# Moving per-unit minima through GpSimd in the last two blocks of a streamed attention, with two reorderings

## The chip, the cores and the metric

One core of a Trainium2 chip runs the whole kernel. The metric is device time in microseconds (us) of that core, from the kernel's start to its end. A core has engines that run side by side and meet only at semaphores: TensorE (matrix products; PE in the profile, PEld for its weight loads), VectorE (DVE), ScalarE (ACT), GpSimd (POOL) and SyncE (SP), which here issues the loads. Matrix products land in PSUM, in eight banks; everything else lies in SBUF, on 128 partitions.

## The reference, cut to what matters

The kernel computes one layer: a cross attention of 128 queries over 12544 context rows, then a gated linear attention, then a mixture of 16 experts. All of the change lies in the cross attention, which takes the first 845 us:

```python
q = _w8a8_linear(x, wq, bq).reshape(B, N, H, D).transpose(0, 2, 1, 3)
k = (cond @ wk.T + bk).reshape(B, L, H, D).transpose(0, 2, 1, 3)
v = (cond @ wv.T + bv).reshape(B, L, H, D).transpose(0, 2, 1, 3)
scores = jnp.einsum('bhnd,bhld->bhnl', q, k) * inv_sqrt_d + mask[:, None]
attn = jax.nn.softmax(scores, axis=-1)
o = jnp.einsum('bhnl,bhld->bhnd', attn, v)
o = o.transpose(0, 2, 1, 3).reshape(B, N, C)
return _w8a8_linear(o, wo, bo)
```

Here N = 128 queries, H = 16 heads of D = 32, C = 512, L = 12544 keys. `_w8a8_linear` rounds its input and its weight to whole numbers between -127 and 127, each row with a scale of its own.

## The kernel before, in words

**Tiling.** The context comes in 25 chunks (256 rows, then 24 of 512). A chunk gives eight groups of projection: k = 0 to 3 are keys of four heads each, k = 4 to 7 are values of 128 rows each. A group is 12 matmuls, since the context and the weights are each split into a high and a low part (c_hi, c_lo; wk_hi, wk_lo; wv_hi, wv_lo) and three of the four products are summed. Groups alternate between two banks (k and v); ScalarE evicts each (lines 779 and 785), and a bank is written again only when its last group has been evicted. Chunks form nine blocks: two chunks in block 0 and in block 8 (384 and 1024 keys: 192 and 256 columns per partition quarter), three in the others (384 columns).

**Units and pairs.** In each block the queries are worked through in 16 units: one group of four heads by 32 queries each. Two units make a pair, p = 0 to 71. For one unit TensorE writes scores for its four heads into four banks; the 128 partitions hold four quarters of 32 queries, each quarter a different quarter of the block's keys (`score`, lines 502 and 508). VectorE then takes score and mask into `prob`, negated, and per head and partition the minimum over the columns and the running minimum, into `nm_raw[:, 0, ...]` (`mask_unit`, line 1019, four times). `combine` (lines 1040 to 1046) joins the four quarters of both units of a pair: three copies bring quarters 1 to 3 to quarter 0, one reduce, three copies bring the result back, into `neg_max`. ScalarE exponentiates (`exponentials`, line 803), VectorE transposes 32 x 32 blocks into `probT` (`turn`, line 1030), and TensorE multiplies with the values for two pairs at a time (`apply`, line 537).

**Order.** Each engine's order is written out by hand. In pair p TensorE does score(2p), one group of projection, score(2p+1), apply in odd pairs, then the pair's other groups. A unit's scores wait for the masks of the unit before, head by head. VectorE does mask(2p), turn(2p-2), mask(2p+1), combine(p), turn(2p-1), then a step of the output weights in early pairs (`wo_step`, pairs 1 to 4). ScalarE does the exponentials of unit 2p-1, evicts the pair's first group, exponentials of two heads of unit 2p, evicts the second group, the other two heads, and evicts the rest. How many groups a pair has is `groups_at`: three in blocks 1 to 6 and in the first two pairs of block 7, then two, one in the last pair of block 7, two, two, one, one, one, one, none, none in block 8.

**Splits.** `SPLITS` says behind which group's eviction ScalarE writes each quarter of a later chunk's c_hi (line 769): behind groups 5, 4, 3 and 2 ahead of the chunk's first group (4, 3, 2, 2 for a block's last chunk). GpSimd follows, c_lo = raw - c_hi (line 935), quarter by quarter. TensorE's first group of a chunk waits for all four quarters of both.

**Between blocks.** `take_drop` (line 1050) takes the change of the running minimum, ScalarE makes a factor of it (808), GpSimd spreads it in four copies (960), TensorE turns it (519), VectorE rescales the sum (1057, 1058) and folds in the block's product (1068).

**Output weights.** `wo_step` 0 is a largest value per row of `wo_nat` and two small operations (lines 999 to 1001), 1 scales it (1077) and spreads the scales (1080), 2 rounds it (1004, 1005), 3 copies the turned scales out of a bank (1087). TensorE turns the rounded weight in pairs 5 and 6 (line 548), ScalarE keeps it (862, 866).

Of the kernel before, what the change touches and what calls it, by code (L numbers as in the profile page):

```python
# [5 lines left out]
ALU = mybir.AluOpType  # L6
# [20 lines left out]
Q = 32  # L27
# [13 lines left out]
COLUMNS = UNITS * HEADS  # L41

# [96 lines left out]
for _c in range(2, NB):  # L139
    for _k in range(CC):  # L140
        _late = block_of(_c) < BLOCKS - 1 and _c == chunks_of(block_of(_c))[-1]
        SPLITS.setdefault(first_group(_c) - (4, 3, 2, 2)[_k] if _late else first_group(_c) - 5 + _k, []).append((_c, _k))
# [39 lines left out]
def perceiver_kernel(nc, x, ctx_first, ctx_rest, mask, wq, bq, wkT, bk, wvT, bv, wo, bo,  # L182
# [3 lines left out]
    with ctx:  # L186
# [148 lines left out]
        max_ready = sem("max_ready")  # L335
        prob_ready = sem("prob_ready")
# [123 lines left out]
        def _(pe):  # L460
# [122 lines left out]
            for p in range(ALL_PAIRS):  # L583
# [18 lines left out]
                if p == WO_STEP + 5:  # L602
# [161 lines left out]
        def _(act):  # L764
# [81 lines left out]
            for p in range(ALL_PAIRS):  # L846
# [13 lines left out]
                if p == WO_STEP + 4:  # L860
# [3 lines left out]
                if p == WO_STEP + 5:  # L864
# [65 lines left out]
        def _(pool):  # L930
            def split(c):
                w = NI * width_of(c)
                for cc in range(CC if c > 1 else CC // 2):
                    pool.wait_ge(ctx_hi_ready, CC * c + cc + 1)
                    nc.gpsimd.tensor_tensor(c_lo[c % 2][:, cc, 0:w], raw[c % 2][:, cc, 0:w],  # L935
                                            c_hi[c % 2][:, cc, 0:w].bitcast(F32), ALU.subtract)\
                      .then_inc(ctx_lo_ready, 1)
# [9 lines left out]
            split(0)  # L947
# [15 lines left out]
            for c in range(1, NB):  # L963
                if c > chunks_of(1)[-1] and c == chunks_of(block_of(c))[0]:
                    spread_factor(block_of(c) - 2)
                split(c)
            for s in range(BLOCKS - 2, BLOCKS):
                spread_factor(s)
# [12 lines left out]
        def _(dve):  # L981
# [42 lines left out]
            def turn(u):  # L1024
# [4 lines left out]
                dve.wait_ge(prob_ready, HEADS * (u + 1))  # L1029
                nc.vector.transpose(probT[:, pair_slot(p), :, 0:tiles_of(s), Q * (u % 2):Q * (u % 2 + 1)],  # L1030
                                    prob[u % PROB_SLOTS][:, :, 0:cols_of(s)]
                                    .rearrange("p r (j a) -> p r j a", a=Q)).then_inc(turned, HEADS)
# [14 lines left out]

            def take_drop(s):
                dve.wait_ge(max_ready, (NI - 1) * PAIRS * (s + 1))
# [20 lines left out]
            def wo_step(n):  # L1070
                scale, inverse = col[:, 40:44], col[:, 44:48]
                if n == 0:
                    dve.wait_ge(wo_landed, 16)
                    scales(scale, inverse, wo_nat[:, :, :], CC)
                elif n == 1:
                    for k in range(CC):
                        nc.vector.tensor_scalar(wo_nat[:, k, :], wo_nat[:, k, :], inverse[:, k:k + 1], ROUND,
                                                ALU.mult, ALU.add)
# [3 lines left out]
                    nc.vector.memset(col[:, 9:10], 0.0).then_inc(wo_scale_ready, 1)  # L1082
                elif n == 2:
                    rounded(wo_q[:, :, :], wo_nat[:, :, :]).then_inc(wo_ready, 1)
                elif n == 3:
# [286 lines left out]
```

## Time and profile before

| | |
|---|---|
| median of three runs | 967.5 us (966.21 to 968.71) |
| the profiled execution | 967.99 us, span 966.3 us |
| PE busy | 918.6 us (95% of the span) |
| DVE busy | 760.3 us (79%) |
| ACT busy | 582.1 us (60%) |
| POOL busy | 211.8 us (22%) |
| cross attention, about | 0 to 845 us |
| blocks 7 and 8, about | 690 to 841 us |

The span is that of the profiled execution, and the time beside it is this same execution's. Busy time adds up all stages; TensorE's matmul ends are modelled, so a busy share near 100% doesn't say that it does useful work all the time. Idle time of an engine counts only where something that sets the end waits for it. The profile names, for each idle stretch, the instruction that ended it.

### The profile page before, as it was taken

The numbers are of one execution on the slowest core, as the hardware profiler recorded it, in microseconds if no ns is written. First come the engines' busy times: TensorE is split into PE (matmuls) and PEld (weight loads), VectorE is DVE, ScalarE is ACT, GpSimd is POOL, SyncE is SP. The second block draws the span as 40 slices with busy tenths as digits, with TensorE's granted clock in tenths as the row PEclk, the third lists the DMA queues.
The fourth block names the chain that finished last, engine by engine and source line by source line (L and its number), as shares of the span: only waits on it lengthen the run. The fifth ranks groups of instructions, "written<-read, shape, count | busy, mean of one in ns | idle before, by whom it ended". The sixth has DMA issues, their size and how long they took to land.

```text
span 966.3 us, 26727 instructions
## 1 busy us (share of the span) xinstructions
PE 918.6 (95%) x10791; PEld 649.2 (67%) x10791; DVE 760.3 (79%) x2022; ACT 582.1 (60%) x1556; POOL 211.8 (22%) x157
## 2 busy tenths in 40 slices
PE   4999999999999999999999999999999999688998
PEld 3766676777677767776777677767766665354886
DVE  7577687778777877787778777877789999856895
ACT  4365666666566656666666666656667555543774
POOL 3112211231123102210221122112211110101697
PEclk9999999999999999999999999999999999698999
DMA  8211211121112111111111111112111101693591
GB/s 221 96 45 45 35 45 45 45 35 45 45 47 34 45 45 50 30 45 45 54 26 45 46 54 26 46 45 57 23 45 46 23 3 27 197 343 114 200 357 43
DMA packets 85645, 69.13 MB, mean 72 GB/s; under 512 B 55425, under 2 KB 75793, under 8 KB 82065
## 3 DMA queue, kind: packets, MB, share of 16 engines
q1 hardware_dynamic: 85136, 67.41, 23.7%
q8 instruction: 85, 1.39, 0.6%
q14 instruction: 40, 0.32, 0.1%
q10 hardware_dynamic: 384, 0.00, 0.0%
HBM read 67.14 MB, written 0.26 MB: 70 GB/s over the span
## 4 chain that ended last, share of the span: by engine, by line
PE 76%; DVE 10%; POOL 4%; ACT 3%; issue 3%; DMA 1%; SPq 1%; POOLq 0%; DVEq 0%; ACTq 0%
PE bank_v L477 14%; PE bank_k L482 13%; PE bank_v L482 11%; PE bank_k L477 11%; PE bank_s L508 9%; PE bank_o L537 8%; DVE prob L1019 3%; POOL expert_lo L976 3%; PE bank_s L730 3%; ACT prob L803 2%; PE bank_t L508 2%; DVE probT L1030 2%; DMA raw<-in_ctx_rest 1%; DVE nm_raw L1040 1%; POOL c_lo L935 1%
## 5 line engine op out<-in xcount | busy, mean ns | idle before, releaser
L803 ACT ACTIVATE prob<-prob,neg_max 128x384 f32<-128x384 f32 (+2 forms) x576 | 330.2, 577 | 243.4 <-DVE neg_max L1046 243.4
L1019 DVE CUSTOM_DVE_ANT_0 prob<-bank_s,mask_sb,neg_max 128x384 f32<-128x384 f32 (+2 forms) x288 | 155.9, 579 | 141.1 <-PE bank_t L508 112.5
L935 POOL TENSOR_TENSOR c_lo<-raw,c_hi 128x512 fp32r<-128x512 f32 (+1 forms) x96 | 123.1, 1286 | 537.1 <-ACT c_hi L769 537.1
L1030 DVE STREAM_TRANSPOSE probT<-prob 128x1536 f32<-128x1536 f32 (+2 forms) x144 | 234.4, 1628 | 3.9 <-ACT prob L803 2.0
L1019 DVE CUSTOM_DVE_ANT_0 prob<-bank_t,mask_sb,neg_max 128x384 f32<-128x384 f32 (+2 forms) x288 | 155.2, 576 | 0.0
L508 PE MATMUL bank_s<-k_ring,q_sb 32*32 32x384 f32 (+1 forms) x2048 | 114.0, 485 | 8.0 <-DVE nm_raw L1019 8.0
L508 PE MATMUL bank_t<-k_ring,q_sb 32*32 32x384 f32 (+1 forms) x2048 | 115.6, 485 | 0.0
L803 ACT ACTIVATION_READ_ACCUMULATOR prob<-prob,neg_max 128x1 f32 x576 | 109.5, 190 | 0.0
L537 PEld LDWEIGHTS bank_o<-probT,v_ring 128*32 128x32 f32 x3200 | 86.1, 112 | 22.5 <-issue 20.4
L537 PE MATMUL bank_o<-probT,v_ring 128*32 128x128 f32 (+1 forms) x3200 | 96.3, 276 | 1.0 <-DVE probT L1030 1.0
L477 PE MATMUL bank_v<-c_hi,wk_hi 128*128 128x512 f32 (+1 forms) x228 | 94.6, 415 | 2.1 <-POOL c_lo L935 1.7
L482 PE MATMUL bank_k<-wv_hi,c_hi 128*128 128x512 f32 x224 | 91.9, 410 | 0.1
L477 PE MATMUL bank_v<-c_lo,wk_hi 128*128 128x512 f32 (+1 forms) x228 | 89.8, 394 | 0.0
L477 PE MATMUL bank_v<-c_hi,wk_lo 128*128 128x512 f32 (+1 forms) x228 | 89.4, 392 | 0.0
L477 PE MATMUL bank_k<-c_hi,wk_hi 128*128 128x512 f32 (+1 forms) x172 | 69.7, 406 | 19.2 <-DVE c_lo L1104 11.6
L482 PE MATMUL bank_k<-wv_lo,c_hi 128*128 128x512 f32 x224 | 87.6, 391 | 0.0
L482 PE MATMUL bank_k<-wv_hi,c_lo 128*128 128x512 f32 x224 | 87.2, 389 | 0.0
L482 PE MATMUL bank_v<-wv_hi,c_hi 128*128 128x512 f32 x168 | 69.0, 411 | 1.9 <-ACT k_ring L779 1.9
L477 PE MATMUL bank_k<-c_lo,wk_hi 128*128 128x512 f32 (+1 forms) x172 | 67.0, 389 | 0.0
L477 PE MATMUL bank_k<-c_hi,wk_lo 128*128 128x512 f32 (+1 forms) x172 | 66.7, 388 | 0.0
L482 PE MATMUL bank_v<-wv_lo,c_hi 128*128 128x512 f32 x168 | 66.4, 395 | 0.0
L976 POOL TENSOR_TENSOR expert_lo<-expert,down_hi 128x1024 fp32r<-128x1024 f32 x16 | 59.8, 3746 | 29.3 <-ACT down_hi L882 29.1
(234 smaller groups left out, 1445.0 us busy)
## 6 DMA issues: line engine op xcount, KB each, us to landing
raw<-in_ctx_rest SPq DMA_DIRECT2D x24, 1024.0 KB, 5.0
expert<-in_wg SPq DMA_DIRECT2D x16, 512.0 KB, 5.5
expert<-in_wu SPq DMA_DIRECT2D x16, 512.0 KB, 6.5
expert<-in_wd SPq DMA_DIRECT2D x16, 512.0 KB, 7.8
mask_sb<-in_mask SPq DMA_DIRECT2D x112, 48.0 KB, 2.3
wk_nat<-in_wkT SPq DMA_DIRECT2D x4, 256.0 KB, 5.9
wv_nat<-in_wvT SPq DMA_DIRECT2D x1, 1024.0 KB, 8.0
wq_nat<-in_wq SPq DMA_DIRECT2D x4, 256.0 KB, 8.8
```

What stands on the lines that cost most here:

```text
L477: mm = nc.tensor.matmul(to[:, 0:w], a[:, cc, k * P:(k + 1) * P], b[:, cc, 0:w], start=(m == 0), stop=(m == 11))
L482: mm = nc.tensor.matmul(to[:, :], keys, b[:, cc, :], start=(m == 0), stop=(m == 11))
L508: mm = nc.tensor.matmul(to[:, 0:P * n].rearrange("p (n j a) -> p n j a", n=n, a=Q), q_sb[rows, g, Q * t:Q * (t + 1)], keys[:, :, :, Q * i: ...
L537: mm = nc.tensor.matmul(to[D * r:D * (r + 1), :, :], v_ring[:, (first + j) % V_SLOTS, h * D:(h + 1) * D], probT[:, slot:slot + b - a, r, j ...
L730: mm = nc.tensor.matmul(ps_s[e % 2][:, :], a[:, c, :], b[:, :, c, :], start=(c == 0 and n == 0), stop=(c == CC - 1 and n == 2))
L803: nc.scalar.activation(held, held, ACT.Exp, bias=neg_max[s % 2][:, n:n + 1], scale=-1.0, accum_out=row_sum[s % 2][:, n:n + 1]).then_inc(pr ...
L935: nc.gpsimd.tensor_tensor(c_lo[c % 2][:, cc, 0:w], raw[c % 2][:, cc, 0:w], c_hi[c % 2][:, cc, 0:w].bitcast(F32), ALU.subtract)\
L976: nc.gpsimd.tensor_tensor(experts_lo[e % EXPERT_SLOTS][:, 2, :], experts_at[e % EXPERT_SLOTS][:, 2, :], down_hi[e % 3][:, :].bitcast(F32), ...
L1019: nc.vector.tensor_tensor_reduce(out=prob[u % PROB_SLOTS][:, r, 0:w], in0=ps_head[r][:, 0:w], in1=mask_sb[:, t, 0:w], scale=-1.0, scalar=n ...
L1030: nc.vector.transpose(probT[:, pair_slot(p), :, 0:tiles_of(s), Q * (u % 2):Q * (u % 2 + 1)], prob[u % PROB_SLOTS][:, :, 0:cols_of(s)] .rea ...
L1040: nc.vector.tensor_copy(held[0:Q, i, :], held[Q * i:Q * (i + 1), 0, :]).then_inc(min_moved, 1)
```

## The change

It has three parts.

1. `SPLITS`: for every chunk but the last of a block, the fourth quarter is split behind the same eviction as the third, one group earlier than before.
2. `wo_step`: the work is cut into five steps for pairs 1 to 5 instead of four for pairs 1 to 4. The largest values are taken in two halves, scaling and rounding too; TensorE's turns of the weight and ScalarE's copies come one pair later.
3. In blocks 7 and 8 `combine` is gone. GpSimd moves the quarters' minima of each unit by six copies (two of 64 partitions, a wait for them on its own semaphore, four of 32), so that all 128 partitions hold all four quarters; VectorE takes one minimum per unit on all partitions (`unit_min`), behind the transpose that follows the unit's masks. The exponentials of a unit wait for that unit alone. GpSimd's subtractions get a place in the order of pairs, since the moves stand between them. At the very end the order around the last factor is another: the last unit's exponentials and its transpose are cut into halves.

The diff, cut (a few waits and declarations are left out):

```diff
-        SPLITS.setdefault(first_group(_c) - (4, 3, 2, 2)[_k] if _late else first_group(_c) - 5 + _k, []).append((_c, _k))
+        SPLITS.setdefault(first_group(_c) - ((4, 3, 2, 2) if _late else (5, 4, 3, 3))[_k], []).append((_c, _k))
...
-                if p == WO_STEP + 4:
+                if p == WO_STEP + 5:
                     pe.wait_ge(wo_scale_kept, 1)
...
-                act.wait_ge(max_ready, (NI - 1) * (p + 1))
+                if s < UNIT_MINIMA:
+                    act.wait_ge(max_ready, (NI - 1) * (p + 1))
+                else:
+                    act.wait_ge(unit_max_ready, u - FIRST_UNIT + 1)
...
+            exponentials(ALL_UNITS - 1, (0, 1))
             make_factor(BLOCKS - 1)
-            exponentials(ALL_UNITS - 1, (0, 1, 2, 3))
+            exponentials(ALL_UNITS - 1, (2, 3))
...
+            def move_quarters(u):
+
+                held, m = nm_raw[u // 2 % 2], HEADS * (u % 2)
+                heads = slice(m, m + HEADS)
+                pool.wait_ge(masked, HEADS * (u + 1))
+                pool.wait_ge(ctx_lo_ready, lows[0])
+                if u >= UNITS:
+                    pool.wait_ge(factor_spread, NT * (u // UNITS))
+                nc.gpsimd.tensor_copy(held[0:2 * Q, 1, heads], held[2 * Q:P, 0, heads]).then_inc(quarter_moved, 1)
+                nc.gpsimd.tensor_copy(held[2 * Q:P, 1, heads], held[0:2 * Q, 0, heads]).then_inc(quarter_moved, 1)
+                pool.wait_ge(quarter_moved, 6 * (u - FIRST_UNIT) + 2)
+                for i in range(NI):
+                    near = Q * (i ^ 1)
+                    nc.gpsimd.tensor_copy(held[Q * i:Q * (i + 1), 2:4, heads], held[near:near + Q, 0:2, heads])\
+                      .then_inc(quarter_moved, 1)
+                pool.wait_ge(quarter_moved, 6 * (u - FIRST_UNIT + 1))
...
+            for p in range(ALL_PAIRS):
+                todo = range(groups_at(p), groups_at(p + 1) if p + 1 < ALL_PAIRS else ALL_GROUPS)
+                if p % PAIRS == 0 and p > 0:
+                    spread_factor(p // PAIRS - 1)
+                if p // PAIRS >= UNIT_MINIMA:
+                    move_quarters(2 * p)
+                for n in todo[0:1]:
+                    for c, cc in SPLITS.get(n, ()):
+                        low(c, cc)
+                if p // PAIRS >= UNIT_MINIMA:
+                    move_quarters(2 * p + 1)
+                for n in todo[1:]:
+                    for c, cc in SPLITS.get(n, ()):
+                        low(c, cc)
+            spread_factor(BLOCKS - 1)
...
+            def unit_min(u):
+
+                m, n = HEADS * (u % 2), column_of(u)
+                dve.wait_ge(quarter_moved, 6 * (u - FIRST_UNIT + 1))
+                nc.vector.tensor_reduce(neg_max[u // UNITS % 2][:, n:n + HEADS],
+                                        nm_raw[u // 2 % 2][:, :, m:m + HEADS].rearrange("p i m -> p m i"), AX.X, ALU.min)\
+                  .then_inc(unit_max_ready, 1)
...
                 if n == 0:
                     dve.wait_ge(wo_landed, 16)
-                    scales(scale, inverse, wo_nat[:, :, :], CC)
+                    nc.vector.tensor_reduce(scale[:, 0:2], wo_nat[:, 0:2, :], AX.X, ALU.max, apply_absolute_value=True)
                 elif n == 1:
...
+                    link(nc.vector.tensor_reduce(scale[:, 2:4], wo_nat[:, 2:4, :], AX.X, ALU.max, apply_absolute_value=True))
+                    link(nc.vector.tensor_scalar(scale, scale, 1.0 / QMAX, EPS_Q, ALU.mult, ALU.max))
+                    link(nc.vector.reciprocal(inverse, scale))
+                elif n == 2:
                     for k in range(CC):
                         ins = nc.vector.tensor_copy(wo_scale_w[:, k, :], scale[:, k:k + 1].to_broadcast([P, P]))
+                    ins.then_inc(wo_scale_ready, 1)
+                    for k in (0, 1):
+                        ins = nc.vector.tensor_scalar(wo_nat[:, k, :], wo_nat[:, k, :], inverse[:, k:k + 1], ROUND,
+                                                      ALU.mult, ALU.add)
                     link(ins)
...
                 elif n == 3:
+                    rounded(wo_q[:, 0:2, :], wo_nat[:, 0:2, :])
...
+                elif n == 4:
+                    rounded(wo_q[:, 2:4, :], wo_nat[:, 2:4, :]).then_inc(wo_ready, 1)
                     dve.wait_ge(wo_scale_turned, 1)
                     nc.vector.tensor_copy(wo_scale_b[:, :], bank["a"][:, :]).then_inc(wo_scale_kept, 1)
...
                     turn(2 * p - 2)
+                if s >= UNIT_MINIMA:
+                    unit_min(2 * p)
                 mask_unit(2 * p + 1)
                 if q == 1 and s >= 1:
                     fold_sums(s - 1)
                     fold(s - 1)
-                combine(p)
+                if s < UNIT_MINIMA:
+                    combine(p)
                 if q == 0 and s >= 1:
                     rescale(s - 1)
                 if p >= 1:
                     turn(2 * p - 1)
+                if s >= UNIT_MINIMA:
+                    unit_min(2 * p + 1)
                 wo_step(p - WO_STEP)
+            turn(ALL_UNITS - 2)
             take_drop(BLOCKS - 1)
-            turn(ALL_UNITS - 2)
-            turn(ALL_UNITS - 1)
+            turn(ALL_UNITS - 1, (0, 2))
+            turn(ALL_UNITS - 1, (2, 4))
```

## Rows read from the trace of the kernel before

**Rows 1.** The page's 40 equal slices, 24.2 us each, in tenths

```profile
DVE  7577687778777877787778777877789999856895
...
PEclk9999999999999999999999999999999999698999
```

**Rows 2.** Waits of TensorE: who, for whom, us in total, times, longest

```profile
PE bank_k L477 <- POOL c_lo L935: 7.3, 6, 1.2
```

**Rows 3.** Timeline of ScalarE: start, us, engine, line, operation, tiles, count [idle before]

```profile
241.78 0.62 ACT L769 ACTIVATE c_hi<-raw 128x512 fp32r<-128x512 f32 x1
...
247.26 0.57 ACT L785 ACTIVATE v_ring<-bank_k 128x512 f32<-128x512 f32 x1
247.74 0.61 ACT L769 ACTIVATE c_hi<-raw 128x512 fp32r<-128x512 f32 x1
```

**Rows 4.** Timeline of GpSimd, the same stretch

```profile
248.43 1.27 POOL L935 TENSOR_TENSOR c_lo<-raw,c_hi 128x512 fp32r<-128x512 f32 x1 [4.66 <-ACT c_hi L769]
```

**Rows 5.** Timeline of TensorE, the same stretch

```profile
249.84 0.47 PE L477 MATMUL bank_k<-c_hi,wk_hi 128*128 128x512 f32 x1 [1.22 <-POOL c_lo L935]
```

**Rows 6.** VectorE's groups by line and form, 40 to 850 us: busy us, mean ns

```profile
L1005 DVE TENSOR_SCALAR wo_q<-wo_nat 128x2048 bf16<-128x2048 f32 x1 | 2.3, 2324 | 0.0
L999 DVE TENSOR_REDUCE col<-wo_nat 128x4 f32<-128x2048 f32 x1 | 2.2, 2245 | 0.0
...
L1077 DVE TENSOR_SCALAR wo_nat<-wo_nat,col 128x512 f32<-128x512 f32 x4 | 1.6, 471 | 0.0
L1004 DVE TENSOR_SCALAR wo_nat<-wo_nat 128x2048 f32<-128x2048 f32 x1 | 1.2, 1184 | 0.0
...
L1080 DVE COPY wo_scale_w<-col 128x128 f32<-128x128 f32 x4 | 0.6, 219 | 0.0
```

**Rows 7.** Timeline of TensorE in block 0

```profile
60.77 0.87 PE L502 MATMUL bank_s<-k_ring,q_sb 32*32 32x192 f32 x16 [0.99 <-DVE nm_raw L1019]
...
82.39 0.87 PE L502 MATMUL bank_s<-k_ring,q_sb 32*32 32x192 f32 x16 [0.91 <-DVE nm_raw L1019]
```

**Rows 8.** The chain that ended last: start, us, what; two groups of projection

```profile
62.31 4.53 PE bank_v L477 x12
...
812.88 4.54 PE bank_v L477 x12
```

**Rows 9.** The chain that ended last, in block 7

```profile
728.28 2.76 PE bank_o L537 x96
...
734.85 2.94 PE bank_v L477 x12
...
738.65 2.94 PE bank_k L482 x12
```

**Rows 10.** Timeline of VectorE in block 8, pair 5

```profile
819.68 0.08 DVE L1019 DVE_READ_ACCUMULATOR2_ANT nm_raw<- 128x1 f32 x1
...
821.18 1.25 DVE L1030 STREAM_TRANSPOSE probT<-prob 128x1024 f32<-128x1024 f32 x1
822.57 0.48 DVE L1019 CUSTOM_DVE_ANT_0 prob<-bank_s,mask_sb,neg_max 128x256 f32<-128x256 f32 x1
...
827.20 0.08 DVE L1019 DVE_READ_ACCUMULATOR2_ANT nm_raw<- 128x1 f32 x1
```

**Rows 11.** Timeline of VectorE in block 7: the transposes behind two combines

```profile
742.58 1.78 DVE L1030 STREAM_TRANSPOSE probT<-prob 128x1536 f32<-128x1536 f32 x1
...
752.25 1.78 DVE L1030 STREAM_TRANSPOSE probT<-prob 128x1536 f32<-128x1536 f32 x1
```

**Rows 12.** Two lines of GpSimd: shortest/median/longest ns, first and last start

```profile
L960 POOL COPY spread<-factor x36: 599/607/614, 121.1 to 840.5; 32x512 f32<-32x512 f32 x36
...
L976 POOL TENSOR_TENSOR expert_lo<-expert,down_hi x16: 2380/4106/4446, 877.9 to 958.9; 128x1024 fp32r<-128x1024 f32 x16
```

**Rows 13.** GpSimd's groups by line and form: busy us, mean ns, idle before

```profile
L935 POOL TENSOR_TENSOR c_lo<-raw,c_hi 128x512 fp32r<-128x512 f32 x94 | 121.3, 1294 | 537.1 <-ACT c_hi L769 537.1
```

**Rows 14.** Timeline of GpSimd at the very start

```profile
0.31 0.10 POOL L1365 MEMSET const-float32-0.0<- 128x1 f32 x1 [0.31 <-issue]
```

More of the change, by code:

```diff
@@ L41 @@
 COLUMNS = UNITS * HEADS
+UNIT_MINIMA = BLOCKS - 2
+FIRST_UNIT = UNITS * UNIT_MINIMA
 GH = 8
@@ L335, in perceiver_kernel @@
         max_ready = sem("max_ready")
+        quarter_moved = sem("quarter_moved")
+        unit_max_ready = sem("unit_max_ready")
         prob_ready = sem("prob_ready")
@@ L601, in _ @@
                     turn_weight(wo_q, ("a",), (0, 1)).then_inc(wo_turned, 1)
-                if p == WO_STEP + 5:
+                if p == WO_STEP + 6:
                     pe.wait_ge(wo_kept, 1)
@@ L859, in _ @@
                     evict_and_split(n)
-                if p == WO_STEP + 4:
+                if p == WO_STEP + 5:
                     act.wait_ge(wo_turned, 1)
@@ L863, in _ @@
                                          ACT.Copy).then_inc(wo_kept, 1)
-                if p == WO_STEP + 5:
+                if p == WO_STEP + 6:
                     act.wait_ge(wo_turned, 2)
@@ L930, in _, with low @@
         def _(pool):
-            def split(c):
+            def low(c, cc):
                 w = NI * width_of(c)
[L933 to L937, printed above, removed]
+                pool.wait_ge(ctx_hi_ready, CC * c + cc + 1)
+                nc.gpsimd.tensor_tensor(c_lo[c % 2][:, cc, 0:w], raw[c % 2][:, cc, 0:w],
+                                        c_hi[c % 2][:, cc, 0:w].bitcast(F32), ALU.subtract).then_inc(ctx_lo_ready, 1)
+                lows[0] = CC * max(c, 1) + (cc + 1 if c > 1 else CC)
+            lows = [0]
             def keys_low(g):
@@ L946, in _ @@
             keys_low(0)
-            split(0)
+            for cc in range(CC // 2):
+                low(0, cc)
             keys_low(2)
@@ L961, in spread_factor @@
                       .then_inc(factor_spread, 1)
[L963 to L968, printed above, removed]
+            def move_quarters(u):
[13 more added lines that the diff above has]
+                pool.wait_ge(quarter_moved, 6 * (u - FIRST_UNIT + 1))
+            for cc in range(CC // 2):
+                low(1, cc)
+            for n in range(4, groups_at(0)):
+                for c, cc in SPLITS.get(n, ()):
[12 more added lines that the diff above has]
+                for n in todo[1:]:
+                    for c, cc in SPLITS.get(n, ()):
+                        low(c, cc)
+            spread_factor(BLOCKS - 1)
             pool.wait_ge(scores_kept, 4)
@@ L1022, in mask_unit, with turn @@
                                                    accum_out=nm_raw[u // 2 % 2][:, 0, m:m + 1]).then_inc(masked, 1)
[L1024 removed]
+            def turn(u, heads=(0, HEADS)):
                 s, p = u // UNITS, u // 2
@@ L1028, in turn @@
                     dve.wait_ge(applied, (p - 1) // 2 if p % 2 == 1 else p // 2 - 1)
[L1029 to L1032, printed above, removed]
+                a, b = heads
+                dve.wait_ge(prob_ready, HEADS * u + b)
+                nc.vector.transpose(probT[:, pair_slot(p), a:b, 0:tiles_of(s), Q * (u % 2):Q * (u % 2 + 1)],
+                                    prob[u % PROB_SLOTS][:, a:b, 0:cols_of(s)]
+                                    .rearrange("p r (j a) -> p r j a", a=Q)).then_inc(turned, b - a)
             def combine(p):
@@ L1164, in _ @@
                     fold(s - 1)
-                combine(p)
+                if s < UNIT_MINIMA:
+                    combine(p)
                 if q == 0 and s >= 1:
```

14 lines of the change are left out of this document (7 added, 7 removed).

## The prediction

> **What bounds the kernel now.** I read the page first. TensorE's clock line is full except at both ends [rows 1], and the chain of waits runs through TensorE nearly all the way, so until about 750 us a microsecond counts only if it is one in which TensorE stands still. Next, TensorE's own waits: 7.3 us in six waits of 1.2 us each, in lines of projection, released by GpSimd's c_lo [rows 2]. Third, one of these six places in time, engine by engine [rows 3 to 5]: ScalarE writes the third quarter of c_hi at 241.78, is idle, and writes the fourth only at 247.74, since that one stands in its order behind the eviction at 247.26, which stands behind exponentials that wait for VectorE's combine. GpSimd subtracts from 248.43 to 249.70, and TensorE, idle for 1.22 us, starts at 249.84. The six lie a block apart, at the first chunk of blocks 2 to 7. Fourth, block 0: TensorE waits 0.99 us at 60.77 and 0.91 us at 82.39 for VectorE, which is at its long output-weight steps [rows 6, 7]. Last, the final two blocks. In block 8 a pair of units takes 7.52 us of a VectorE that is never idle (819.68 to 827.20), and the combine takes 1.50 us of it: last mask read at 819.68, next transpose at 821.18 [rows 10]. In block 7 VectorE's pair is 9.67 us [rows 11], and the chain still runs through TensorE's groups without a gap [rows 9]: there both are near their limit.
>
> **Part A, the fourth split one group earlier.** It goes behind the eviction next to the third split (241.78 plus 0.62), where ScalarE is idle. c_hi is then there at some 243, c_lo after one more subtraction of 1.3 us behind the third's, near 245, against TensorE's need at 249.84 minus 1.22, that is 248.62. The wait goes: six times 1.22, **-7.3 us**. No instruction is added. Next late is the eviction at 247.26, which frees the bank of that very group: it ends at 247.83, 0.8 us before the need, so nothing takes the wait's place. That cover thins by whatever TensorE arrives early; if it vanished, each place would still give 1.2 minus the lateness. TensorE is the bound up to the next block (3 x 2.94 + 2 x 0.86 + 2.76 / 2 = 11.9 us per pair of three groups [rows 9], against VectorE's 9.67), so the gain isn't given back. Bounds -6.0 and -7.3.
>
> **Part B, output weights in five steps instead of four.** Step 0 was a reduce of 2.25 us [rows 6] with two small operations behind it; now half the reduce, 1.1. The mask behind it comes at least 1.1 us earlier; TensorE's wait of 0.99 goes, and its scores aren't paced by the masks (60.77 to 62.31 is 1.54 us [rows 7, 8]; scores of twice the columns take 0.86 undisturbed, 734.85 to 738.65 less 2.94 [rows 9], so I take 0.5): 1.0 more. At 82.39 the rounding, 1.18 + 2.32, stood ahead; now four small copies of 0.22 and two of the four multiplies of 0.47, 1.8 at most [rows 6]. Again 0.91 + 1.0. Sum **-3.9**. The rest moves to pairs 4 and 5: 2.6 us and 2.4 us (half the rounding, 1.75, and the copy out of PSUM). VectorE is busy there for 0.6 to 0.7 of the time (the slices from 72 to 121 us [rows 1]), some 3 us idle in a pair, so masks come up to 1 us late, but TensorE needs them only one projected group (2.94 us) later: nothing. Without that cover it would be 1 us in each of two pairs. The transposes of the weights move a pair later, with the same count and the same copies on ScalarE: nothing. The group behind the first wait took 4.53 us where its like take 2.94 [rows 8, 9]: half clock, after the sparse stretch. If it is spared, 1.6 us more; I count nothing, since no such loss followed the second wait. Bounds -2 and -5.5.
>
> **Part C, the quarters of blocks 7 and 8.** VectorE drops the combine, 1.50 us per pair, and gets two reduces of 128 x 4, bounded by the combine's own 0.2 us each: 1.1 us less per pair. But each new reduce waits for GpSimd: hop in, two copies, hop to itself, four copies, hop out. Queued behind that wait are the next mask, behind it the scores on TensorE, and ScalarE's exponentials. What covers the wait is the transpose between mask and reduce: 1.39 us in block 8 (821.18 to 822.57 [rows 10]), 1.9 in block 7 (1.78 [rows 11] and the same gap of 0.14). A hop is 0.07 us (c_hi ends at 247.74 + 0.62 = 248.36, c_lo starts at 248.43 [rows 3, 4]). A GpSimd copy of 4 or 8 elements doesn't exist in the trace. Upper end: the spread copy of 512 columns, 0.61 us [rows 12]. Lower end: a memset of one column, 0.10 us [rows 14]. Subtractions of 512 and 1024 columns take 1.294 and at least 2.380 [rows 12, 13], so their fixed part is 0.21, and a tiny copy should be nearly all fixed part: I take **0.21**. Latency L = 3 x 0.07 + 6 x 0.21 = **1.5 us** (bounds 0.8 and 3.9).
>
> Block 8: mask plus transpose is (7.52 - 1.50) / 2 = 3.01 per unit, so the mask is 1.62. New unit 1.62 + 1.5 + 0.2 = 3.32 instead of 3.76, a pair 0.88 less. Of its pairs the last five are VectorE's; TensorE's group at half clock, 4.54 us at 812.88 [rows 8], takes one of them: 4 x 0.88 = -3.5. Pairs 1 and 2 run by TensorE's apply and two groups: nothing. Block 7: VectorE could do 9.67 - 1.1 = 8.57, with L covered, but TensorE needs four groups, an apply and four scores per two pairs: 4 x 2.94 + 2.76 + 4 x 0.86 = 17.96, 8.98 a pair [rows 9]. So 0.69 less for four pairs, -2.8, then TensorE has one group and the last pair gives VectorE's 1.1. In the first pair of block 8 GpSimd must first spread the factor, 4 x 0.61 = 2.4 us [rows 12], ahead of the moves. If VectorE's mask ends a microsecond into that, the moves start some 1.5 us late (bounds 0 and 2.4): 1.5 - 1.1 = +0.4. The c_lo subtractions now share GpSimd's order with the moves, in four pairs of block 7; a double one may hold a move by 0.6 us, within the 0.4 of spare cover and TensorE's bound: nothing. The new order at the end (last transpose and last exponentials in halves around the factor) replaces combine and four exponentials ahead of the factor by two transposes, a reduce and the drop, about equal: nothing, within 0.5. Sum -2.8 - 1.1 + 0.4 - 3.5 = **-7.0**.
>
> GpSimd and VectorE at once: GpSimd's spread copies take 599 to 614 ns wherever they fall, beside masks and transposes too [rows 12], while its subtraction in the expert stage goes from 2.38 to a median of 4.1 us beside VectorE's two-input subtractions. The Trainium skill (SBUF — State Buffer, "SBUF: two separate sides") says that the shared port pair is an exclusive lock, held for the whole instruction, between a GpSimd operation and a VectorE one that uses two ports or reads two SBUF tensors. By that rule, only if the transposes held the pair, the moves would start after them: L = 1.4 + 1.5, and this change would be slower, as in the rival below; the spread copies speak against it, and the expert stage agrees with the rule.
>
> **Sum.** -7.3 - 3.9 - 7.0 = -18.2 us. It is made against the profiled execution, 967.99 us (span 966.3), 0.5 above the median of the three runs, 967.5; from the median it gives **949.3 us**.
>
> **Rivals.** (1) *The moves are somewhat long*: L between 1.94 (where a unit of block 8 breaks even: 3.76 - 1.62 - 0.2) and 2.5 (the same for block 7: a unit of 4.84, its mask 4.84 - 0.75 - 1.92 = 2.16, so 4.84 - 2.16 - 0.2 = 2.48). Part C then gives between -3 and +8: 953 to 964. For it: six instructions one behind the other, and a self-wait in between. Against: the fixed part of 0.21. (2) *The wait takes over, and it is slower than before*: the last two blocks cost 16 x (L - 1.94) + 12 x (L - 2.48) (16 units of block 8, and of block 7 those twelve that TensorE's three groups per pair don't cover), which passes A and B's 11.2 at L = 2.57, 0.39 us a copy. At 0.5 a copy L is 3.2 and the time about 985; the upper end, 0.61 and L = 3.9, gives some 1005. It is one mechanism: VectorE idle ahead of the reduce, by GpSimd, in all 32 units. (3) *Part A's wait finds a successor*: the eviction or ScalarE's fuller order late by a microsecond in each block, A gives 1 or 2 us: 955. The idle ScalarE from 242.4 to 246 speaks against it. (4) *The clock pays too*: the half-clock groups at 62 and 815 both go and a copy is as short as the memset (L 0.8, under the cover): 4 us more, 945.
>
> **How the numbers follow.** Forecast (946.5 to 952.5) 0.50, rival (1) 0.20, (2) 0.10, (3) 0.12, (4) 0.08. A measurement of this kernel can tell 0.3% from no change, 2.9 us. Faster by more is the forecast, (3), (4) and nearly all of (1) less some doubt about all three parts: 0.84; within it 0.06; slower 0.10. The range leaves out (2), the worst of (1) and the best of (4): 944.5 to 961.
>
> **What would show it.** A: TensorE's waits no longer list c_lo six times. B: the waits near 60 and 82 are gone; total of block 0 about 4 us less. C: GpSimd's six copies end within 1.4 to 1.7 us of the mask's last read, pairs in block 8 take about 6.6 us, in block 7 about 9.0. VectorE idle ahead of the new reduce by more than 0.5 us per unit would make C wrong; ScalarE's eviction in place of c_lo would make A wrong.

## The result, and the profile after

The changed kernel takes **944.5 us** (median of 4 runs, 942.58 to 946.07), the kernel before 966.86 us beside it (median of 4). The ratio is 0.9765, with a 95% interval of 0.9741 to 0.979: 22.7 us less by the ratio, where 18.2 were forecast. The median lies on the very edge of the range, 944.5 to 961, and the time by the ratio, 966.86 x 0.9765 = 944.1 us, just outside it. The profiled execution of after is its fastest, 942.58 us (span 940.9), so two profiles side by side show 25.4 us. Some 3 of these are chance; 2.1 of them lie in the start and the tail (last column of the table).

The page of after: 40 slices of 23.5 us, as in [rows 1].

```profile
DVE  6579688778777877787778777877779988756995
...
PEclk9999999999999999999999999999999999699999
```

The slices look much as before; what changed is in the waits.

Waits of TensorE in after (who, for whom, us in total, times, longest):

```profile
PE bank_k L482 <- DVE c_lo L1168: 11.6, 1, 11.6
PE bank_s L513 <- DVE nm_raw L1061: 5.5, 5, 1.5
PE bank_a L524 <- POOL spread L971: 3.2, 1, 3.2
...
PE bank_v L482 <- POOL c_lo L943: 1.6, 1, 1.6
```

The six waits of [rows 2] are gone; what is left for c_lo is one wait of 1.6 us at 104, in block 0, which [rows 2] didn't list (before it took 1.7, at 111). The waits near 60 and 82 us of [rows 7] are gone too. GpSimd's first spread of the factor in each block is a good mark in time; two neighbours in after:

```profile
488.96 2.61 POOL L971 COPY spread<-factor 32x512 f32<-32x512 f32 x4 [8.53 <-ACT factor L816]
...
583.13 2.61 POOL L971 COPY spread<-factor 32x512 f32<-32x512 f32 x4 [8.53 <-ACT factor L816]
```

They are 94.17 us apart, 95.44 before (the same two marks at 500.69 and 596.12). The whole ledger by these marks, in us, block 0 counted from VectorE's first mask (40.33 before, 39.36 after) to the first spread. All rows are profiled executions; A, B and C are the parts alone, from the experiments below:

| kernel | block 0 | 1 | 2 to 6, each | 7 | 8 | rest of the span |
|---|---|---|---|---|---|---|
| before | 80.79 | 93.26 | 95.44 | 82.76 | 64.20 | 127.78 + 40.33 |
| after | 75.80 | 91.30 | 94.17 | 76.98 | 59.99 | 126.64 + 39.36 |
| A | 80.14 | 92.17 | 94.17 | 84.10 | 64.21 | 127.85 + 38.50 |
| B | 77.02 | 92.36 | 95.45 | 82.79 | 65.25 | 126.45 + 38.39 |
| C | 80.56 | 93.26 | 95.45 | 76.78 | 61.64 | 126.71 + 38.71 |
| A and C | 78.52 | 92.16 | 94.17 | 76.97 | 59.97 | 126.26 + 39.0 |

The start and the tail differ by 1 to 2 us between executions of kernels that are equal there; block 8 differs by up to 3 us between two executions of the changed kernel (below). Blocks 1 to 7 repeat to 0.1 us.

Part C in block 7, GpSimd: two copies, four copies, two subtractions back to back (x2), and the next unit's copies, which stand behind them in its order.

```profile
703.51 0.18 POOL L982 COPY nm_raw<-nm_raw 64x4 f32<-64x4 f32 x1 [0.63 <-DVE nm_raw L1061]
703.75 0.18 POOL L983 COPY nm_raw<-nm_raw 64x4 f32<-64x4 f32 x1
704.00 0.91 POOL L987 COPY nm_raw<-nm_raw 32x8 f32<-32x8 f32 x4
705.46 2.56 POOL L943 TENSOR_TENSOR c_lo<-raw,c_hi 128x512 fp32r<-128x512 f32 x2 [0.55 <-ACT c_hi L774]
708.14 0.18 POOL L982 COPY nm_raw<-nm_raw 64x4 f32<-64x4 f32 x1
```

VectorE beside it, and then one unit of block 8:

```profile
703.36 1.77 DVE L1073 STREAM_TRANSPOSE probT<-prob 128x1536 f32<-128x1536 f32 x1
705.06 0.14 DVE L1095 TENSOR_REDUCE neg_max<-nm_raw 128x4 f32<-128x16 f32 x1
705.28 0.62 DVE L1061 CUSTOM_DVE_ANT_0 prob<-bank_s,mask_sb,neg_max 128x384 f32<-128x384 f32 x1
...
709.57 0.18 DVE L1095 TENSOR_REDUCE neg_max<-nm_raw 128x4 f32<-128x16 f32 x1 [0.36 <-POOL nm_raw L987]
...
783.59 1.24 DVE L1073 STREAM_TRANSPOSE probT<-prob 128x1024 f32<-128x1024 f32 x1
785.22 0.18 DVE L1095 TENSOR_REDUCE neg_max<-nm_raw 128x4 f32<-128x16 f32 x1 [0.39 <-POOL nm_raw L987]
785.34 0.48 DVE L1061 CUSTOM_DVE_ANT_0 prob<-bank_s,mask_sb,neg_max 128x256 f32<-128x256 f32 x1
...
786.97 1.24 DVE L1073 STREAM_TRANSPOSE probT<-prob 128x1024 f32<-128x1024 f32 x1
```

A copy takes 0.18 us and its successor starts 0.24 later. From the last mask's end (703.44) to the end of the moves (704.91) is 1.5 us, the L of the forecast. In block 7 the transpose covers it, and the reduce runs from 705.06 in the transpose's last moments and the gap behind it: the next mask starts 1.92 us after the transpose's start, as it did without a reduce (1.78 and the gap of 0.14 in [rows 11]). The reduce costs nothing there. Behind the two subtractions the moves are late, and VectorE waits for them for 0.36 us. In block 8 a unit is 786.97 - 783.59 = 3.38 us, forecast 3.32, of which 0.39 is VectorE idle.

### The profile page after: what moved, and what is told of

Read it like the earlier page. It is cut to its first block and busy times, and to the rows that moved or that the text cites. A ratio compares the mean times of both kernels' runs of the same rounds, so it can differ in the third digit from the quotient of the medians.

```text
span 940.9 us, 26905 instructions
## 1 busy us (share of the span) xinstructions
PE 904.7 (96%) x10789; PEld 643.1 (68%) x10791; DVE 742.9 (79%) x1945; ACT 583.5 (62%) x1556; POOL 249.1 (26%) x349
## 3 DMA queue, kind: packets, MB, share of 16 engines
q1 hardware_dynamic: 85136, 67.41, 24.2%
## 5 line engine op out<-in xcount | busy, mean ns | idle before, releaser
L1073 DVE STREAM_TRANSPOSE probT<-prob 128x1536 f32<-128x1536 f32 (+3 forms) x145 | 234.5, 1617 | 2.2 <-ACT prob L811 0.7
L513 PE MATMUL bank_s<-k_ring,q_sb 32*32 32x384 f32 (+1 forms) x2048 | 111.9, 485 | 5.5 <-DVE nm_raw L1061 5.5
```

The lines of the kernel that those rows point to most:

```text
L513: mm = nc.tensor.matmul(to[:, 0:P * n].rearrange("p (n j a) -> p n j a", n=n, a=Q), q_sb[rows, g, Q * t:Q * (t + 1)], keys[:, :, :, Q * i: ...
L1073: nc.vector.transpose(probT[:, pair_slot(p), a:b, 0:tiles_of(s), Q * (u % 2):Q * (u % 2 + 1)], prob[u % PROB_SLOTS][:, a:b, 0:cols_of(s)] ...
```

## The experiments

Each time is compared with the kernel before on the same chip; a difference in us is the ratio less one, times the before of those runs (965.0 to 967.1 us). The diffs are cut to their main lines.

**The three parts alone, and the whole.**

```diff
- SPLITS.setdefault(first_group(_c) - (4, 3, 2, 2)[_k] if _late else first_group(_c) - 5 + _k, [])
+ SPLITS.setdefault(first_group(_c) - ((4, 3, 2, 2) if _late else (5, 4, 3, 3))[_k], [])
```

> The kernel before with part A alone: the fourth split one group earlier, in the first six blocks that wait for it. By the prediction's sum: -7.3 us (about 959.5), TensorE's six waits for c_lo gone, the block's period from 95.44 to 94.22 us. By the theory that A is the mis-sized term, since the trace with all three parts has the block's period shorter by 1.27 us and the first one by 1.96: -8.3 us or more. By the theory that A leans on the other parts (a VectorE freed earlier): less than -6.5.

Measured: ratio 0.9925 (0.9907 to 0.9944), **-7.2 us**. The six waits are gone, and each period is 94.17.

Part B alone is the kernel before with the new `wo_step` and, a pair later, TensorE's turns of the weight and ScalarE's two copies.

> The kernel before with part B alone: output weights in five steps. By the prediction's sum: -3.9 us (about 963.0), the two waits near 60 and 82 us gone, and the group of projection at 62.31 still at half clock. By the theory that the group of projection at half clock, which the prediction counted at nothing, is what failed: -5.5 us (961.4), and the granted clock between 60 and 68 us is full instead of 0.79 and 0.78. The six waits of TensorE for c_lo, 1.2 us each, must stand as they did.

Measured: 0.9969 (0.9955 to 0.9984), **-3.0 us**, the size of the forecast term; the clock from 60 to 68 us is full. By the profile blocks 0 and 1 are 4.7 us shorter and block 8 is 1.05 longer. The six waits for c_lo stand as expected, and one more has come, which part A takes away again:

```profile
84.23 0.47 PE L477 MATMUL bank_k<-c_hi,wk_hi 128*128 128x512 f32 x1 [0.77 <-POOL c_lo L935]
```

Part C alone is the changed kernel with the old splits and the old `wo_step`.

> The kernel before with part C alone: GpSimd moves the quarters' minima in blocks 7 and 8, and VectorE takes their minimum once a unit. By the prediction's sum: -7.0 us (about 959.9). By the theory that the new reduce costs VectorE next to nothing, since 0.14 us of it lie in the gap behind the transpose and not 0.2 behind it: 0.15 us less in each of some 24 units that VectorE paces, so -10 us (957). By the theory that the rest of the gain, above the forecast's -18.2, comes from the clock and from A and B: -7.

Measured: 0.9901 (0.9885 to 0.9918), **-9.6 us**: the size by the theory of the hidden reduce, not the forecast's.

> The changed kernel again, on the same chip as its three parts alone: -22.4 us (944.5). If the parts add up, the sum of the three differences is within 1.5 us of this one; if B or A leans on another part (each brings TensorE forward, and whoever is next late would show only with all of them), the three together give less than the sum; more than the sum would mean that one part covers another's cost.

Measured: 0.9771 (0.975 to 0.9792), **-22.1 us**. The three parts give 19.8, 2.3 us less. Each of the four differences is known to 1.5 to 2 us only, so the times don't show that the parts help one another. The table shows one place where they do, by 1.3 us: part A alone makes block 7 longer, 84.10 instead of 82.76 us, and with part C it doesn't. This is the place, in part A alone, VectorE first, then GpSimd:

```profile
740.53 0.61 DVE L1019 CUSTOM_DVE_ANT_0 prob<-bank_t,mask_sb,neg_max 128x384 f32<-128x384 f32 x1
741.07 0.09 DVE L1019 DVE_READ_ACCUMULATOR2_ANT nm_raw<- 128x1 f32 x1
741.19 1.66 DVE L1040 COPY nm_raw<-nm_raw 32x8 f32<-32x8 f32 x3
742.88 0.20 DVE L1042 TENSOR_REDUCE neg_max<-nm_raw 32x8 f32<-32x32 f32 x1
743.11 0.55 DVE L1046 COPY neg_max<-neg_max 32x8 f32<-32x8 f32 x3
```

```profile
739.90 2.54 POOL L935 TENSOR_TENSOR c_lo<-raw,c_hi 128x512 fp32r<-128x512 f32 x2 [3.31 <-ACT c_hi L769]
```

Three copies of the combine take 1.66 us instead of 0.55, and the first of them ends when GpSimd's subtraction ends, at 742.44. The mask at 740.53 ran beside the same subtraction in its usual time. Such a place is in block 0 of the kernel before too: 1.65 us at 75.06. The first copy there takes 0.16 us; the second starts at 75.25 and takes 1.27, beside a subtraction from 75.20 to 76.49. I had seen neither when I predicted; the longest copy of that line there is 1266 ns, the median 160. In blocks 1 to 6 of both kernels a group of three copies beside a subtraction mostly takes 0.74 to 0.78 us: there the subtraction is nearly over.

**The copies written as reductions** over an axis of one, with part A and without it:

```diff
- nc.vector.tensor_copy(held[0:Q, i, :], held[Q * i:Q * (i + 1), 0, :])
+ nc.vector.tensor_reduce(held[0:Q, i, :], held[Q * i:Q * (i + 1), 0, :].unsqueeze(2), AX.X, ALU.min)
...
- nc.vector.tensor_copy(to[Q * i:Q * (i + 1), :], to[0:Q, :])
+ nc.vector.tensor_reduce(to[Q * i:Q * (i + 1), :], to[0:Q, :].unsqueeze(2), AX.X, ALU.min)
```

> Part A alone, with VectorE's six small copies of each combine written as reductions over an axis of one (the same values moved; a reduce of 32 x 8 takes 0.20 us in the trace before, a copy 0.16 to 0.18). In part A alone one copy of the combine takes 1.27 us instead of 0.16, starting at 741.19 inside GpSimd's subtraction of 739.90 to 742.44 and ending with it, and block 7 is 1.34 us longer than before; the masks and transposes that run beside the same subtraction take their usual time. Theory 1: a copy of VectorE can't start while GpSimd's subtraction runs, a reduce can: no instruction of the combine is over 0.25 us in blocks 1 to 7, block 7 is 1.1 us shorter than in part A alone less 0.04 x 6 for each of some six combines that VectorE paces, so about equal in total (958 to 960), and the long one at 741 is gone. Theory 2: anything that crosses partitions there is held by GpSimd: a reduce of some 1.3 us stands in the same place.

Measured: 0.986 (0.9836 to 0.9884), **-13.5 us**, so 6.3 better than part A alone where I expected no difference; the first theory is right about what is held, and I had underrated what it costs. The group of this operation (min/median/max ns, first and last start):

```profile
L1040 DVE TENSOR_REDUCE nm_raw<-nm_raw x216: 148/149/155, 44.2 to 821.7; 32x8 f32<-32x8 f32 x108
```

None of 216 is held, and each is 0.01 us shorter than a copy. Eleven groups of three fall beside a subtraction and take 0.51 or 0.52 us like the others; the one in block 7, VectorE and GpSimd:

```profile
736.61 0.51 DVE L1040 TENSOR_REDUCE nm_raw<-nm_raw 32x8 f32<-32x8 f32 x3
```

```profile
735.33 2.54 POOL L935 TENSOR_TENSOR c_lo<-raw,c_hi 128x512 fp32r<-128x512 f32 x2 [3.32 <-ACT c_hi L769]
```

Block 7 is 82.56 (84.10), block 0 is 75.72 (80.14). Some 1.6 us of the gain in block 0 are TensorE's clock, 0.58 from 80 to 84 us in part A alone and full here.

> The kernel before with VectorE's copies of the combine written as reductions, and nothing else of the change. With part A there the same edit took 6.4 us off in the measured time; in the traces 4.4 of them in block 0 (from the first mask to the first spread 80.14 to 75.72 us, as short as with part B), 1.5 in block 7. By the theory that part B's gain in block 0 is mostly the relief of masks that wait behind a combine held by GpSimd's subtraction: -4.5 to -5 us in block 0, as B there; block 7, where before had no copy held, -0.2; sum -5 (962). By the theory that this needs part A: 0 to -1, and the waits of 0.99 and 0.91 us stand.

Measured: 0.9951 (0.9933 to 0.9969), **-4.7 us**. Block 0 is 75.77 us, no longer than with part B, and TensorE's wait near 80 us is gone though the rounding of the output weights is still ahead of that mask; the first one stays, at 0.55 us. So the wait of 0.91 at 82.39 was not the rounding's alone: the held copy at 75.06 had made VectorE late, and taking either away is enough.

**GpSimd loaded on purpose.** Seven more subtractions of 128 x 512, with their results unused, in the last seven pairs of block 8:

```diff
+ pool.wait_ge(masked, 2 * HEADS * (p + 1))
+ nc.gpsimd.tensor_tensor(junk[:, :], two_tiles, two_tiles, ALU.subtract)
```

> The kernel before, with one more subtraction of 128 x 512 on GpSimd (two inputs, result unused) in each of the last seven pairs of block 8, started by the same last mask that starts VectorE's combine. GpSimd is otherwise idle there. Theory 1 (VectorE's copies wait for the end of GpSimd's subtraction): each combine's first copy takes 1.27 us instead of 0.16, so 7 x 1.1 = +7.7 us (973.5). Theory 2 (the slow copies have another cause): 0, within 1 us.

Measured: 1.0047 (1.0029 to 1.0065), **+4.5 us**; block 8 goes from 64.20 to 69.79, +5.6. These subtractions take 1.04 us, not 1.27, and the first of them (788.85) is over before its combine (790.04), whose three copies take 0.54 us. In each of the other six combines they take 1.36 or 1.37, so the price by the first theory is 6 x 0.8 = 4.9. VectorE and GpSimd at one of these:

```profile
823.93 1.36 DVE L1048 COPY nm_raw<-nm_raw 32x8 f32<-32x8 f32 x3
825.33 0.20 DVE L1050 TENSOR_REDUCE neg_max<-nm_raw 32x8 f32<-32x32 f32 x1
825.57 0.55 DVE L1054 COPY neg_max<-neg_max 32x8 f32<-32x8 f32 x3
```

```profile
824.04 1.04 POOL L974 TENSOR_TENSOR junk<-mask_sb 128x512 f32<-128x512 f32 x1 [7.95 <-DVE nm_raw L1027]
```

> The changed kernel with the same seven subtractions of GpSimd in the last seven pairs of block 8, put behind the second unit's moves. VectorE has masks, transposes and reduces there and no copy. Theory 1: nothing is held, GpSimd has 1.9 us free between two units' moves against 1.3: 0 within 1 us (944.8). Theory 2 (VectorE is slowed by GpSimd at work, whatever the operation): +4 us or more, and masks or transposes above their 0.48 and 1.24 us.

Measured: 0.9768 (0.9748 to 0.9789), as without them; masks and transposes keep their 0.48 and 1.24 us. The same work of GpSimd costs VectorE 0.8 us where it meets copies, and nothing that these runs show where it meets masks, transposes and reductions.

> Parts A and C without B. With part C VectorE has no copies left in blocks 7 and 8, so part A should keep all that it wins up to block 7: blocks 1 to 6 give -1.09 and five times -1.27 as in part A alone, block 7 -6.0 as in part C alone (77.0, not 84.1), block 8 -3 to -4. Sum about -7.9 - 6 - 3.5 = -17.5 (948.5); the changed kernel's -22.1 less this is what B is worth, 4 to 5 us. If the parts only add as they measured alone (-7.2 and -9.6): -16.8. One group of projection at half clock must stand in block 0, as in every kernel without part B so far.

Measured: 0.9798 (0.9777 to 0.9819), **-19.5 us**, 2 more than expected. Block 7 is 76.97, as said. The last line was a miss: no group of block 0 is at half clock here. Windows of TensorE (the value behind POOL's busy time is the granted clock), from 80 to 84 us, here and in part A alone:

```profile
80.00:84.00 4.00, 4.00 (x33) 3.10 (x26) 3.60 (x18) 0.44 (x2) 2.44 (x2) 1.00 0.00 0
```

```profile
80.00:84.00 4.00, 4.00 (x17) 3.15 (x14) 3.60 (x17) 0.53 (x3) 1.99 (x2) 0.58 0.00 0
```

Both kernels have the same waits in block 0 (0.6 and 0.9 us), and block 0 is 78.52 against 80.14: 1.6 us, by the clock alone. It is spared at one time and struck at another: of five profiles with the second wait four were struck (before, before with GpSimd loaded, A, C), and of the twelve without it none. The loss goes with the waits, but what starts it isn't shown: in the two kernels with the old code throughout it followed the first wait, in A and C the second.

**How long may the moves be.** The four copies between neighbours issued twice, then three times (the result is the same):

```diff
+ for more in range(MORE):
+     pool.wait_ge(quarter_moved, MOVES * (u - FIRST_UNIT) + 2 + 4 * more)
      for i in range(NI):
```

> The changed kernel with the four copies between the quadrants issued twice (the same result), so ten copies a unit instead of six. The trace of the changed kernel has four copies from start to end in 0.91 us, so the latency from mask to reduce goes from 1.5 to 2.5 us. By the prediction's rival, in which each unit of block 8 pays all of it above its cover (the transpose of 1.25 and a gap): 16 x 1.0 = 16 us, and in block 7 twelve units pay what is above the cover of 1.9, some 0.6 us, of which half is TensorE's anyway: +3 to +7; sum +19 to +23 over the changed kernel. By the rival's own threshold it would be only just at break-even with the kernel before (L 2.57 gives 0 of 18.2): within 2 us of 966.9. If GpSimd's latency is mostly covered elsewhere, less than +10.

> The same with the four copies issued three times (fourteen copies), so a latency of about 3.4 us. Block 8: 16 x 1.9 = +31 us; block 7: twelve to sixteen units x (3.4 - 1.9 - 0.2) = +16 to +21, now clear of TensorE's bound; sum +47 to +52 over the changed kernel, some 994 us, slower than before. The step from ten to fourteen copies should be 16 x 0.97 + 14 x 0.97 = 29 us, more than the step from six to ten.

Measured: 962.22 us, ratio 0.996 (0.9942 to 0.9978), and 989.26 us, 1.0234 (1.0215 to 1.0253): +18 and +45 over the changed kernel, with 27 us between them (expected +19 to +23, +47 to +52 and 29, so each somewhat less). VectorE in block 8, with ten copies and with fourteen:

```profile
801.67 1.24 DVE L1076 STREAM_TRANSPOSE probT<-prob 128x1024 f32<-128x1024 f32 x1
804.25 0.18 DVE L1098 TENSOR_REDUCE neg_max<-nm_raw 128x4 f32<-128x16 f32 x1 [1.35 <-POOL nm_raw L990]
```

```profile
822.06 1.24 DVE L1076 STREAM_TRANSPOSE probT<-prob 128x1024 f32<-128x1024 f32 x1
825.61 0.18 DVE L1098 TENSOR_REDUCE neg_max<-nm_raw 128x4 f32<-128x16 f32 x1 [2.31 <-POOL nm_raw L990]
```

The idle time goes 0.39, 1.35, 2.31, so 0.96 for four copies, in each of the last twelve units of block 8. With ten copies most units of block 7 have begun to wait too, for 0.8 us. With L at 1.5 + 0.96 = 2.46 the kernel is 3.9 us ahead of before, and 0.96 more costs 27, so it would be level with before at L = 2.6. The second rival's mechanism and its threshold, 2.57, hold; its premise, a copy of 0.39 us or more, did not.

**What is left of the wait.** The new reduce behind the first head of the next mask, in blocks 7 and 8; the old order at the end; both in one, with the reduce moved in block 8 only:

```diff
-                mask_unit(2 * p + 1)
+                mask_unit(2 * p + 1, 2 * p if s >= UNIT_MINIMA else None)
```

> The changed kernel with VectorE's new reduce put behind the first head of the next unit's mask (not for a block's last unit). If the wait of 0.39 us ahead of the reduce is what VectorE loses in block 8, it is covered by the mask's first head (0.4 us): 16 x 0.39 = 6 us less at most, of which the first pairs of block 8 and those that TensorE holds give nothing: -3 to -5 us, and the wait for nm_raw L987 falls below 0.1 us in most units. Against it: the reduce, now between two heads of a mask and not behind a transpose, loses the gap that hid it and costs 0.2 us in each of 30 units, so about -1 us. If TensorE or ScalarE bounds block 8 by now: 0.

> The changed kernel with the end order of before (drop ahead of the last two transposes, all four exponentials of the last unit behind the factor). The prediction priced the new order at nothing within 0.5 us. The tail from the last spread to the end is 1.1 us shorter in the changed kernel than before; by the theory that the new order brings it: +1.1 us. By the prediction: 0 within 0.5.

> The changed kernel with two edits: in block 8 alone the new reduce stands behind the first head of the next unit's mask (not for the last unit), and the end has the order of before. In the trace with the reduce moved in both blocks, a unit of block 8 went from 3.38 to 3.10 us and one of block 7 from 4.08 to 4.17. So 0.28 x 11 units that VectorE paces = -3 us in block 8, nothing in block 7, and 0 to -1 from the end order: 941 to 942. By the theory that a shorter unit in block 8 only meets TensorE's group at half clock, or the tail's: within 1 us of the changed kernel, 944.5.

Measured: 0.9766 (0.9746 to 0.9785), 0.9752 (0.9734 to 0.977) and 0.9748 (0.9734 to 0.9762). VectorE in the first of them:

```profile
783.48 0.48 DVE L1061 CUSTOM_DVE_ANT_0 prob<-bank_s,mask_sb,neg_max 128x256 f32<-128x256 f32 x1
783.89 0.08 DVE L1061 DVE_READ_ACCUMULATOR2_ANT nm_raw<- 128x1 f32 x1
783.89 0.18 DVE L1097 TENSOR_REDUCE neg_max<-nm_raw 128x4 f32<-128x16 f32 x1
784.00 0.47 DVE L1061 CUSTOM_DVE_ANT_0 prob<-bank_s,mask_sb,neg_max 128x256 f32<-128x256 f32 x1
```

The wait is gone and a unit of block 8 is 3.10 us, but one of block 7 is 4.17 instead of 4.08, and the time doesn't move: my -3 to -5 was wrong. With the edit in block 8 alone that block is 57.33 us in the profile against 59.99, but the measured gain over the changed kernel, 1 or 2 us, is within the intervals. In both versions some of it is given back by the clock: one unit of block 8 takes 4.5 us instead of 3.10. The end order is worth nothing that these runs show, as forecast.

> The version with the reduce behind the first mask in block 8 and the old end order (940.5), and in blocks 0 to 6 the copies of the combine written as reductions. In its like the copies held by GpSimd are 1.09, 1.63, 0.52 us in block 0 and 0.85 in block 1, but TensorE has no wait in block 0 from 48 to 100 us. So if TensorE is the bound there: 0 within 1 us (940). If block 1's held copy is what makes its period 91.3 us: up to -0.9.

Measured: 939.06 us, 0.9724 (0.97 to 0.9748), the fastest version: **26.7 us** under before. Its interval just reaches that of the changed kernel (0.9741 to 0.979), so its lead over 0.9765 is likely but not shown.

## Why the prediction missed, step by step

**Part A**, -7.3: the size was right. Alone it measured -7.2 (-9.0 to -5.4), and the waits found no successor in blocks 1 to 6 (rival 3 is out): five periods of 1.27, and 1.1 in block 1. "The gain isn't given back" was wrong by itself: moving TensorE forward also moves GpSimd's subtractions against VectorE's combines, and 1.3 us are given back in block 7, unless part C is there.

**Part B**, -3.9: the waits went and the price of the waits was right. With A and C in place, block 0 goes from 78.52 to 75.80 and block 1 from 92.16 to 91.30, together -3.6. The step that failed is "if it is spared, 1.6 us more; I count nothing": the clock's 1.6 us were in the profile of before, in all but one of the five profiles that have the second wait, and in none of the others. My reason, that no such loss followed the second wait, was one execution's; in parts A and C alone the loss followed the second wait and not the first. Blocks 0 and 1 together are 6.95 us shorter in the two profiles, where -3.9 and one wait of part A, -1.2, were forecast: 1.85 missed. And the cause that I gave for the second wait was not the only one: a held copy stood ahead of that mask as well.

**Part C**, -7.0: the mechanism was right, the size was not; it measured -9.6 alone. The step that failed is the term for block 7, "0.69 less for four pairs, -2.8, then TensorE has one group and the last pair gives VectorE's 1.1", together -3.9; it measured -5.8 (82.76 to 76.98). It can be read off every second transpose, one to a pair, before and after:

```profile
717.63 1.77 DVE L1030 STREAM_TRANSPOSE probT<-prob 128x1536 f32<-128x1536 f32 x1
...
756.35 1.78 DVE L1030 STREAM_TRANSPOSE probT<-prob 128x1536 f32<-128x1536 f32 x1
...
766.02 1.77 DVE L1030 STREAM_TRANSPOSE probT<-prob 128x1536 f32<-128x1536 f32 x1
...
775.18 1.78 DVE L1030 STREAM_TRANSPOSE probT<-prob 128x1536 f32<-128x1536 f32 x1
```

```profile
703.36 1.77 DVE L1073 STREAM_TRANSPOSE probT<-prob 128x1536 f32<-128x1536 f32 x1
...
721.54 1.77 DVE L1073 STREAM_TRANSPOSE probT<-prob 128x1536 f32<-128x1536 f32 x1
...
739.52 1.78 DVE L1073 STREAM_TRANSPOSE probT<-prob 128x1536 f32<-128x1536 f32 x1
...
747.67 1.78 DVE L1073 STREAM_TRANSPOSE probT<-prob 128x1536 f32<-128x1536 f32 x1
...
755.39 1.77 DVE L1073 STREAM_TRANSPOSE probT<-prob 128x1536 f32<-128x1536 f32 x1
```

The four pairs at the floor came as forecast, 18.2 and 18.0 us for two against 17.96, and gain 2.6 (38.72 to 36.16). But behind them two pairs gained and not one: 9.67 went to 8.15 and 9.16 to 7.72, so 1.5 and 1.4 where one gain of 1.1 was forecast (the last 0.3 lies between the last transpose and the mark). Block 7 has five pairs with two groups of projection and one with one; the forecast counts four and one, and puts the fifth at nothing without a reason. And a pair that VectorE paces gains the whole combine of 1.50, not 1.1, since the reduce of 0.2 us that I put on VectorE's path runs in the gap behind the transpose. Block 8, forecast -3.1 with its first pair: -4.2 in the profile of after, -2.6 in part C alone. The forecast let a group at half clock take one pair; in the profile of after no group of block 8 is slow (all 3.0 to 3.1 us), in that of part C two are (4.6). There the first pair did lose what was forecast: the moves wait for the spread, and VectorE is idle for 1.28 us at 758.45. A second profile of the changed kernel had block 8 at 63.08 us, with two units of 4.20 and 5.74 instead of 3.37 behind groups of 4.6 and 5.5 us (granted clock 0.60 from 776 to 780, 0.50 from 792 to 796); so a half-clock group there costs 0.8 to 2.4 us when it strikes, and whether a kernel is struck changes from one execution to the next. Blocks 0 and 1 missed by 1.85, block 7 by 1.9 and block 8 by 1.1, together 4.8; by the ratio the sum missed by 4.5.

**L = 1.5 us**: right, and a copy costs 0.24 with its gap, against 0.21 taken from the fixed part of the long subtractions. Rivals 1 and 2 fall with it. Rival 4, 945, came out nearest, half by luck: its clock came true in the profile of after, at 62 us and in block 8, though in the second profile not in block 8; its short copy was wrong, and the rest of the time is C's size.

**The lock.** I weighed the rule of the Trainium skill (SBUF — State Buffer, "SBUF: two separate sides") against the transposes and the spread copies only. GpSimd's moves beside transposes were not held (0.18 us each at 703.51), nor transposes by subtractions. What it does hold are VectorE's copies, which I did not ask about, since the change removes them: 1.27 us for one of 0.16.

## What to carry to other kernels

Before moving an operation's time, ask what it collides with: a VectorE copy from SBUF to SBUF can cost the rest of whatever GpSimd subtraction is running, so look at the longest of a group, not the mean; a small reduce over an axis of one does the same move without the risk. A tiny instruction placed behind a long transpose may cost nothing, and one whose wait the transpose covers neither; count the cover first, then the instructions, and the threshold comes out right. A half-clock group behind a stall is part of the stall's price: put it in the sum at its frequency, not at zero because one of two stalls was spared in one execution.

## What was not expected of the hardware

A VectorE copy of 32 x 8 numbers, 0.16 us, takes up to 1.27 us when GpSimd subtracts two tensors of 128 x 512: it ends with the subtraction (76.52 against 76.49 in the kernel before). So the engines of this kernel meet not only at semaphores. Masks (one operand in PSUM, one in SBUF), transposes and reductions beside the same subtraction keep their times. The Trainium skill accounts for it on two pages: the lock above, and the page VectorE: DVE Perf Modes, in "The perf-mode tier table (the rule you actually need)", which has an fp32 `tensor_copy` in SBUF at 2× and `tensor_reduce` at 1×, and says that the mode 2×_2P takes both read ports. These runs agree, though they show only who is held and not by which port: 216 reductions took 148 to 155 ns each, and 216 copies of the same data in the kernel before up to 1266. That page's "Rules for kernel authors" calls `tensor_reduce` the slowest operation and advises to consider restructuring; here the measurement decides: at 32 x 8 it was 0.01 us shorter than the copy, and the kernel with it 4.7 us faster.
